# The two openings of a four-stage Flamingo block: another order of requests, folds, conversions and first tile

## The chip, the cores and the metric

The kernel runs on one core of one Trainium2 chip. Its engines are TensorE (PE, matrix products), VectorE (DVE), ScalarE (ACT), GpSimd (POOL) and SyncE (SP), which here issues nearly all transfers. The metric is the device time of one execution in microseconds (us). Before the change the median of three runs is 1373.46 us (1373.07 to 1375.33). All rows below come from one profiled execution, which took 1375.52 us, with a span of 1373.7 us from its first instruction to its last.

## What is computed

The reference applies four residual stages to x, four batches of 512 tokens of 256 numbers, with a context of 1601 rows of 256 per batch:

```
x = x + tanh(g_xattn[0]) * _L0_xattn_ref(_layernorm(x), ctx_1024, Wq_c, bq_c, Wk_s, ...)   # both ways, gated
x = x + tanh(g_ffn[0])   * _L0_ffn_ref(_layernorm(x), router_w, up_w, down_w)              # 8 experts, top 4
x = x + tanh(g_xattn[1]) * _L1_xattn_ref(_layernorm(x), ctx_1024, Wq, bq, Wk, bk, ...)     # plain cross attention
x = x + tanh(g_ffn[1])   * _L1_ffn_ref(_layernorm(x), gate_w, gate_b, w1, b1, w2, b2)      # 8 experts, top 2
```

An attention stage computes `scores = (x @ Wq.T + bq) @ (ctx @ Wk.T + bk).T * scale`, a softmax over the context, and the product with the values. The kernel never forms the keys. It multiplies the two weight matrices once ("fold": Wq.T @ Wk), so that queries go straight against the raw context; the biases become a column that is added to the queries (`offset`) and a row (`pull_row`) whose product with the normalized x gives one number per token (`rcol`), which joins the softmax's bias.

## The kernel before, in words

Every fp32 operand of a large product is split into a high and a low part (`_hi`, `_lo`), and a product is three matmuls, high by high, high by low and low by high (`three`, L431 to L434). For data that comes from memory, `convert` makes the two: one engine rounds a copy (`high_part`), then DVE subtracts it from the original (`low_part`); `who` says which engine takes the high part. A piece of context or weights waits in a staging slot until its low part is made, and only then can SP ask for the next piece in that slot (`fetch`). What TensorE puts into a PSUM bank leaves it in the same two steps, on ACT (`act_high`, L565) and on DVE (`dve_low`, L572).

The program is written engine by engine, in five functions a stage, and the order of calls in them is the order of instructions. Engines meet only at semaphores. SP's queue is in order as well: a request behind one that waits is not made. The change touches the openings of the two attention stages, layer 0 at the start of the span and layer 1 at about 840 us. The steps of an opening are:

- SP asks for the small constants, for x of batch 0, for the first weights piece `("w", 0, 0)`, then for four pieces of context columns (`cc`), the second weights piece, four pieces of context rows (`cr`) and the third weights piece (`sync_attention_0`).
- DVE measures x (`vector_measure`, L655 to L662), POOL takes the power (L668, L671), ACT applies it (`scalar_apply`, L690) and TensorE turns the normalized rows into columns (`tensor_turn_x`, L705).
- TensorE folds the weights in one piece: 12 matmuls for the product and 16 of two columns each for the bias columns (`tensor_fold`, L757), and in layer 0 one more (L762).
- TensorE makes the queries of batch 0, 12 matmuls of 512 columns (`tensor_first_queries`), and the pull row (`tensor_pull_row`, L792).
- TensorE makes the scores of the first tile of 128 tokens, 24 matmuls of 402 columns (`tensor_first_scores`); DVE takes their maximum in two halves (L971, L973) and makes the bias (L984), ACT takes the exponential (L1000). In that wait TensorE multiplies another pair of weights (`tensor_fold_back` in layer 0, `tensor_fold_output` in layer 1) and then turns the exponentials (L1027). Then it scores the second tile, and the regular loop over tiles begins.

PSUM has eight banks. Banks 0 to 3 hold scores, 4 to 6 are a ring (`gen`) from which each result takes the next one as soon as what it held last has been read, and 7 collects the mixed values (`mix_bank`). `gen.lend` gives a name to a bank outside the ring.

## Time and profile before

| | before |
|---|---|
| median of three runs | 1373.46 us (1373.07 to 1375.33) |
| the profiled execution | 1375.52 us |
| its span | 1373.7 us |
| TensorE busy | 1316.8 us, 96% of the span |
| VectorE / ScalarE / GpSimd busy | 57% / 54% / 35% |
| mean granted TensorE clock | 0.985 of full speed |

A row of the timeline gives the start, the duration, the engine with its line, the operation, what it writes and reads, the count of merged instructions and, in brackets, how long the engine stood idle before it and what ended that.
### The profile page before, as it was taken

How to read it: one execution, taken by the hardware profiler on the slowest of the kernel's cores; microseconds unless marked ns; L12 is line 12 of the kernel's file. 1: busy time of each engine (PE TensorE's matmuls, PEld its weight loads, DVE VectorE, ACT ScalarE, POOL GpSimd, SP SyncE). 2: the span in 40 equal slices, each digit the busy share in tenths (PEclk: the TensorE clock that was granted, in tenths of full speed). 3: DMA queues.
4: the chain of work that ended last, by engine and by line, in shares of the span. 5: the costliest groups of instructions: out<-in, count | busy, mean ns of one | idle time of the engine just before them, and what ended most of it. 6: DMA issues, size and time to landing. Idle time of an engine off the chain costs nothing. (4 is left out here: it accounts for less than half of the span.)

```text
span 1373.7 us, 25412 instructions
## 1 busy us (share of the span) xinstructions
PE 1316.8 (96%) x9798; PEld 1235.8 (90%) x9798; DVE 779.8 (57%) x1738; ACT 735.2 (54%) x1405; POOL 482.7 (35%) x378
## 2 busy tenths in 40 slices
PE   5999999999989999999999998999999999999996
PEld 5987969879669999999999998999999889999996
DVE  6566786785773535445445234576776865356322
ACT  5365465555545556555555554455554645666644
POOL 0101001000026646556556543120210256677533
PEclk9999999999989999999999999999999999999998
DMA  7102031220335536445353334031212276564322
GB/s 248 41 12 93 21 126 47 68 93 1 101 105 137 151 54 154 117 89 147 73 139 64 53 61 125 0 126 51 83 36 93 78 228 167 111 167 110 55 46 41
DMA packets 73676, 127.49 MB, mean 93 GB/s; under 512 B 7952, under 2 KB 53664, under 8 KB 73504
## 3 DMA queue, kind: packets, MB, share of 16 engines
q1 hardware_dynamic: 46816, 81.92, 18.1%
q0 software_dynamic: 26688, 43.34, 16.8%
q8 instruction: 100, 1.64, 0.5%
q14 instruction: 72, 0.59, 0.1%
HBM read 100.44 MB, written 24.79 MB: 91 GB/s over the span
## 5 line engine op out<-in xcount | busy, mean ns | idle before, releaser
L2622 DVE TENSOR_TENSOR m_hidden_lo<-m_act_out,m_hidden_hi 128x512 fp32r<-128x512 f32 x224 | 154.8, 692 | 351.8 <-ACT m_hidden_hi L2551 308.3
L434 PE MATMUL banks<-m_down_hi,m_hidden_hi 128*128 128x256 f32 x896 | 259.0, 289 | 1.2 <-DVE m_hidden_lo L2622 0.8
L434 PE MATMUL banks<-m_down_lo,m_hidden_hi 128*128 128x256 f32 x896 | 255.2, 285 | 0.0
L434 PE MATMUL banks<-m_down_hi,m_hidden_lo 128*128 128x256 f32 x896 | 255.2, 285 | 0.0
L434 PE MATMUL banks<-m_xt_hi,m_up_hi 128*128 128x256 f32 x640 | 184.1, 288 | 2.1 <-issue 2.1
L434 PE MATMUL banks<-m_xt_hi,m_up_lo 128*128 128x256 f32 x640 | 180.7, 282 | 0.0
L434 PE MATMUL banks<-m_xt_lo,m_up_hi 128*128 128x256 f32 x640 | 180.6, 282 | 0.0
L434 PEld LDWEIGHTS banks<-m_down_hi,m_hidden_hi 128*128 128x128 f32 x896 | 171.7, 192 | 5.8 <-DVE m_hidden_lo L2622 1.5
L434 PEld LDWEIGHTS banks<-m_down_lo,m_hidden_hi 128*128 128x128 f32 x896 | 171.6, 192 | 0.0
L434 PEld LDWEIGHTS banks<-m_down_hi,m_hidden_lo 128*128 128x128 f32 x896 | 171.5, 191 | 0.0
L2707 POOL DMA_INDIRECT m_other_block<-rows,list_i x84 | 94.8, 1129 | 153.8 <-DVE list_i L1606 88.4
L2551 ACT ACTIVATE m_hidden_hi<-m_act_out 128x512 fp32r<-128x512 f32 x224 | 141.7, 633 | 7.1
L2727 POOL DMA_INDIRECT residual<-m_y,list_i x56 | 96.0, 1714 | 103.3 <-ACT m_y L2533 87.3
L434 PEld LDWEIGHTS banks<-m_xt_hi,m_up_hi 128*128 128x128 f32 x640 | 122.0, 191 | 2.5 <-issue 2.5
L434 PEld LDWEIGHTS banks<-m_xt_lo,m_up_hi 128*128 128x128 f32 x640 | 122.0, 191 | 0.1
L434 PEld LDWEIGHTS banks<-m_xt_hi,m_up_lo 128*128 128x128 f32 x640 | 121.9, 191 | 0.0
L2543 ACT ACTIVATE m_act_out<-banks 128x512 f32<-128x512 f32 x144 | 86.0, 598 | 52.3 <-PE banks L434 47.8
L434 PE MATMUL banks<-a_ctx_rows_hi,a_probs_t_hi 128*128 128x256 f32 x384 | 109.6, 286 | 0.0
L434 PE MATMUL banks<-a_ctx_rows_lo,a_probs_t_hi 128*128 128x256 f32 x384 | 108.1, 282 | 0.0
L434 PE MATMUL banks<-a_ctx_rows_hi,a_probs_t_lo 128*128 128x256 f32 x384 | 108.1, 281 | 0.0
L1000 ACT ACTIVATE a_probs<-banks,nbias 128x1206 f32<-128x1206 f32 x32 | 40.7, 1271 | 98.6 <-DVE nbias L984 98.3
L668 POOL TENSOR_TENSOR norm_out_rstd<-norm_out_rstd,minus_half 128x4 f32<-128x4 f32 x8 | 11.2, 1406 | 231.8 <-DVE norm_out_rstd L662 231.8
(390 smaller groups left out, 3421.7 us busy)
## 6 DMA issues: line engine op xcount, KB each, us to landing
stage<-in_up SPq DMA_DIRECT2D x22, 512.0 KB
stage<-in_down SPq DMA_DIRECT2D x21, 512.0 KB
stage<-in_ctx_rows SPq DMA_DIRECT2D x20, 512.0 KB
stage<-in_ctx_cols SPq DMA_DIRECT2D x24, 402.0 KB
m_stage<-in_down SPq DMA_DIRECT2D x10, 512.0 KB
m_stage<-in_up SPq DMA_DIRECT2D x9, 512.0 KB
rows<-xn SPq DMA_DIRECT2D x8, 528.0 KB, 3.3
stage<-in_ctx_picked SPq DMA_DIRECT2D x8, 512.0 KB
```

What stands on the lines that cost most here:

```text
L434: mm = q.e.matmul(dst, a, b, start=first and n == 0, stop=last and n == 2, skip_group_check=True)
L668: q.e.tensor_tensor(r, r, minus_half[:, :], ALU.pow).then_inc(*powers.mark((which, layer, b, "power")))
L1000: q.e.activation(p[:, 0:full].rearrange("p (c w) -> p c w", w=CW), ps[:, 0:CHUNKS - 1, 0:CW], ACT.Exp, bias=nbias[:, i:i + 1], scale=SCALE ...
L2543: q.e.activation(a, src, gelu[0]).then_inc(*activated.mark((layer, n, h)))
L2551: q.e.activation(m.hidden[h][0], a, ACT.Copy).then_inc(*hidden_hi.mark((layer, n, h)))
L2622: q.e.tensor_tensor(lo, m.act[(n * HP + h) % ACTS], f32(hi), ALU.subtract).then_inc(*hidden_lo.mark((layer, n, h)))
L2707: q.e.indirect_dma_start(out=g[:, i, :], out_offset=None, in_=rows_d[layer][0:known, :], in_offset=bass.IndirectOffsetOnAxis(ap=list_i[:, ...
L2727: q.e.indirect_dma_start(out=acc_d[layer], out_offset=bass.IndirectOffsetOnAxis(ap=at, axis=0), in_=m.y[:, i, :], in_offset=None, compute_ ...
```

## The change

In layer 0's opening SP asks for x first, then the first weights, then the constants, and waits until x is there before it asks for the context. ACT and DVE take the weights ahead of the constants. DVE also makes the high part of the first context piece. The fold is split: high by high before the low part exists, then the bias columns of one side (`n` = 1), then the other products, then the turning of x, then the columns of the other side. Its results and the turned x stand in banks 0 to 3. TensorE multiplies constants (`keep_warm`, results unused) 32 times at the start and 5 times ahead of the queries. In both layers the queries are made one half after the other, the pull row stands in the middle of the first scores, and on DVE the first maximum stands ahead of other work: of three of the four `vector_bias` tiles, in layer 0 of the low parts of the context rows, in layer 1 of the measure of batch 1, whose apply on ACT moves too. The results of `tensor_fold_back` and `tensor_fold_output` that took a bank of the ring for a bias now stand in `mix_bank`, for which `tensor_mix` of layer 1 has one more wait.

```diff
+        def keep_warm(q, n):
+            q.wait_ge(*powers.of("ones"))
+            for _ in range(n):
+                q.e.matmul(mix_bank[:, 0:2 * P], shared[0][:, 0:P], shared[0][:, 0:2 * P], start=True, stop=True,
+                           skip_group_check=True)
...
             if kind in ("cc", "cr"):
+                if (kind, *n) == ("cc", 0, 0, 0, 0):
+                    return "d", "d"
...
-                if (name, layer, b) == ("xl", 1, 0):
+                if (name, b) == ("xl", 0):
                     bank = gen.lend(use, ps[:, 2 + k, :])
...
+        def tensor_fold_columns(q, layer, n):
+            _, cb = fold_banks(layer)
+            b_, w = ((names[layer][0], WK), (names[layer][1], WQ))[n]
+            q.wait_ge(*ready(("w", layer, 0)))
+            q.wait_ge(*set_up.of("pair"))
...
+        def tensor_fold_products(q, layer, parts):
+            mb, _ = fold_banks(layer)
             for m in range(KD):
                 for k in range(KD):
+                    for a, b in parts:
+                        mm = q.e.matmul(mb[:, m * D:(m + 1) * D], wt(layer, WQ, k, m * P)[a], wt(layer, WK, k, 0, D)[b],
...
-        def tensor_first_queries(q, layer):
...
         def tensor_first_scores(q, layer):
...
+                if k == 0:
+                    tensor_pull_row(q, layer)
...
         def tensor_mix(q, layer, b, i):
...
+                q.wait_ge(*x_out.of("fold_bo"))
...
         def sync_attention_0(q):
             first = context(0, 0)
+            sync_x(q, 0, 0)
+            fetch(q, ("w", 0, 0), slots_0)
             sync_start(q)
-            sync_x(q, 0, 0)
-            for piece in [("w", 0, 0), *first[0:4], ("w", 0, 1), *first[4:8], ("w", 0, 2)]:
+            q.wait_ge(*x_in[0].of(0, 0))
+            for piece in [*first[0:4], ("w", 0, 1), *first[4:8], ("w", 0, 2)]:
...
         def tensor_attention_0(q):
-            tensor_fold(q, 0)
+            keep_warm(q, 32)
+            q.wait_ge(*hi_act.of(("w", 0, 0)))
+            tensor_fold_products(q, 0, ((0, 0),))
+            q.wait_ge(*ready(("w", 0, 0)))
+            tensor_fold_columns(q, 0, 1)
+            tensor_fold_products(q, 0, ((0, 1), (1, 0)))
             tensor_turn_x(q, "xl", 0, 0)
+            tensor_fold_columns(q, 0, 0)
+            keep_warm(q, 5)
             tensor_queries(q, 0, 0)
-            tensor_pull_row(q, 0)
...
         def scalar_attention_0(q):
+            convert(q, "a", [("w", 0, 0)])
             scalar_start(q)
-            convert(q, "a", [("w", 0, 0)])
             scalar_apply(q, "in", 0, 0)
-            convert(q, "a", first[0:3])
             scalar_fold(q, 0)
             scalar_turn_x(q, "xl", 0, 0)
-            convert(q, "a", [first[3], ("w", 0, 1), first[4]])
-            scalar_queries(q, 0, 0)
+            convert(q, "a", first[1:3])
+            scalar_queries(q, 0, 0, [first[3:4], [("w", 0, 1)]])
             scalar_pull_row(q, 0)
-            convert(q, "a", first[5:8])
+            convert(q, "a", first[4:8])
...
         def vector_attention_0(q):
-            vector_start(q)
             vector_measure(q, "in", 0, 0)
             convert(q, "d", [("w", 0, 0)])
-            convert(q, "d", pieces[0:3])
+            vector_start(q)
+            convert(q, "d", pieces[0:1])
             vector_fold(q, 0)
             vector_turn_x(q, "xl", 0, 0)
-            convert(q, "d", [pieces[3], ("w", 0, 1), pieces[4]])
-            vector_queries(q, 0, 0)
-            vector_bias(q, 0, 0)
-            convert(q, "d", pieces[5:8])
+            vector_fold_columns(q, 0)
+            convert(q, "d", pieces[1:3])
+            vector_queries(q, 0, 0, [pieces[3:4], [("w", 0, 1)]])
+            vector_bias(q, 0, 0, range(1))
...
+                    if b == 0 and i == 1:
+                        convert(q, "d", context(0, 0)[4:6])
                     if i < TT:
                         vector_scores(q, 0, b, i)
+                    if b == 0 and i == 1:
+                        convert(q, "d", context(0, 0)[6:8])
...
         def tensor_attention_1(q):
             tensor_turn_x(q, "xl", 1, 0)
-            tensor_fold(q, 1)
-            tensor_pull_row(q, 1)
+            tensor_fold_columns(q, 1, 1)
+            tensor_fold_products(q, 1, ((0, 0), (0, 1), (1, 0)))
+            tensor_fold_columns(q, 1, 0)
             tensor_queries(q, 1, 0)
...
         def scalar_attention_1(q):
...
+                if t == 1:
+                    scalar_apply(q, "in", 1, 1)
...
         def vector_attention_1(q):
             vector_turn_x(q, "xl", 1, 0)
             vector_fold(q, 1)
+            vector_fold_columns(q, 1)
             vector_queries(q, 1, 0)
-            vector_bias(q, 1, 0)
+            vector_bias(q, 1, 0, range(1))
             vector_wide(q)
-            vector_measure(q, "in", 1, 1)
...
                     vector_turn_probs(q, 1, *of_tile(t - 1))
+                if t == 1:
+                    vector_measure(q, "in", 1, 1)
...
```

Three places show what moves. The first is VectorE at the very start of the program; before it stood as follows (`small_pair` is the split of the constants that the bias columns need, `norm_in_*` the measure of x).

```order
L598 TENSOR_SCALAR half_bg<-small 128x2
L600 TENSOR_SCALAR small<-small,tanh_g 128x256
L603 TENSOR_TENSOR dots<-small 128x2 x2
L604 CAST small_pair<-small 128x46
L606 TENSOR_TENSOR small_pair<-small,small_pair 128x46
L655 BN_STATS norm_in_stats<-a_x 128x6 x4
L658 BN_AGGR norm_in_moments<-norm_in_stats 128x2 x4
L661 TENSOR_SCALAR norm_in_shift<-norm_in_moments 128x4
L662 TENSOR_SCALAR norm_in_rstd<-norm_in_moments 128x4
L544 TENSOR_TENSOR a_weights_lo<-stage,a_weights_hi 128x1024
```

And now, on the same engine:

```order
L664 BN_STATS norm_in_stats<-a_x 128x6 x4
L667 BN_AGGR norm_in_moments<-norm_in_stats 128x2 x4
L670 TENSOR_SCALAR norm_in_shift<-norm_in_moments 128x4
L671 TENSOR_SCALAR norm_in_rstd<-norm_in_moments 128x4
L553 TENSOR_TENSOR a_weights_lo<-stage,a_weights_hi 128x1024
L607 TENSOR_SCALAR half_bg<-small 128x2
L609 TENSOR_SCALAR small<-small,tanh_g 128x256
L612 TENSOR_TENSOR dots<-small 128x2 x2
L613 CAST small_pair<-small 128x46
L615 TENSOR_TENSOR small_pair<-small,small_pair 128x46
L547 CAST a_ctx_cols_hi<-stage 128x804
L553 TENSOR_TENSOR a_ctx_cols_lo<-stage,a_ctx_cols_hi 128x804
```

The measure and the weights have moved ahead of the constants. The second place is VectorE around the first maximum of layer 0; before (`peak` and `top` are its two halves, `nbias` what the exponential waits for):

```order
L544 TENSOR_TENSOR a_ctx_rows_lo<-stage,a_ctx_rows_hi 128x1024 x2
L544 TENSOR_TENSOR a_ctx_rows_lo<-xn,a_ctx_rows_hi 128x256
L971 TENSOR_REDUCE peak<-banks 128x1
L973 TENSOR_REDUCE top<-banks 128x1
L975 SCALAR_TENSOR_TENSOR top<-top,peak,rcol 128x1
L984 TENSOR_SCALAR nbias<-rcol,top 128x1
```

And now:

```order
L910 ISA a_probs,rcol<-a_probs,a_pull_row,fold_cols 128x256
L910 ISA rcol 128x1
L967 TENSOR_REDUCE peak<-banks 128x1
L969 TENSOR_REDUCE top<-banks 128x1
L971 SCALAR_TENSOR_TENSOR top<-top,peak,rcol 128x1
L980 TENSOR_SCALAR nbias<-rcol,top 128x1
L910 ISA a_probs,rcol<-a_probs,a_pull_row,fold_cols 128x256
```

One tile of the bias stands ahead of the maximum and three behind it, and the context rows' low parts have gone behind the first turned exponentials. The third place is VectorE in layer 1, from the last steps ahead of the first maximum to the second tile's; before (`a_bv_wide` belongs to the output's bias, `norm_in_*` is batch 1's measure):

```order
L1396 CAST a_bv_wide_hi<-small_pair 128x256
L1396 CAST a_bv_wide_lo<-small_pair 128x256
L655 BN_STATS norm_in_stats<-a_x 128x6 x4
L658 BN_AGGR norm_in_moments<-norm_in_stats 128x2 x4
L661 TENSOR_SCALAR norm_in_shift<-norm_in_moments 128x4
L662 TENSOR_SCALAR norm_in_rstd<-norm_in_moments 128x4
L971 TENSOR_REDUCE peak<-banks 128x1
```

And now, from the two instructions that follow the first maximum and the bias tiles:

```order
L581 TENSOR_TENSOR a_weights_lo<-banks,a_weights_hi 128x512
L1405 SCALAR_TENSOR_TENSOR small<-banks,tanh_g,small 128x256
L581 TENSOR_TENSOR a_probs_t_lo<-banks,a_probs_t_hi 128x512 x2
L581 TENSOR_TENSOR a_probs_t_tail_lo<-banks,a_probs_t_tail_hi 65x128
L581 TENSOR_TENSOR a_probs_t_lo<-banks,a_probs_t_hi 128x512
L664 BN_STATS norm_in_stats<-a_x 128x6 x4
L667 BN_AGGR norm_in_moments<-norm_in_stats 128x2 x4
L670 TENSOR_SCALAR norm_in_shift<-norm_in_moments 128x4
L671 TENSOR_SCALAR norm_in_rstd<-norm_in_moments 128x4
L975 TENSOR_REDUCE top<-banks 128x1
```

Batch 1's measure has moved from ahead of the first maximum to behind the last of the first tile's turned exponentials.

## Rows read from the trace of the kernel before

**Rows 1.** The page, busy time, share of the span and count of TensorE.
```profile
PE 1316.8 (96%) x9798; PEld 1235.8 (90%) x9798; DVE 779.8 (57%) x1738; ACT 735.2 (54%) x1405; POOL 482.7 (35%) x378
```

**Rows 2.** Table of windows, two stretches of layer 0 (columns as told above).
```profile
0.00:10.68 10.68, 0.00 (x1) 0.00 (x1) 4.72 (x18) 3.86 (x6) 1.68 (x8) 1.00 0.82 287
...
40.00:100.00 60.00, 60.00 (x388) 54.96 (x387) 37.84 (x98) 30.93 (x68) 3.62 (x3) 1.00 0.05 15
```

**Rows 3.** Timeline, layer 0's opening up to the first scores.
```profile
3.63 0.17 DVE L598 TENSOR_SCALAR half_bg<-small 128x2 f32<-128x2 f32 x1 [2.22 <-DMA small<-in_small]
...
5.30 1.41 DVE L655 BATCH_NORM_STATS2 norm_in_stats<-a_x 128x6 f32<-128x256 f32 x4 [0.60 <-DMA a_x<-in_x]
...
8.31 1.06 ACT L536 ACTIVATE a_weights_hi<-stage 128x1024 fp32r<-128x1024 f32 x1 [4.47 <-DMA stage<-in_aw]
...
9.40 1.23 DVE L544 TENSOR_TENSOR a_weights_lo<-stage,a_weights_hi 128x1024 fp32r<-128x1024 f32 x1 [2.00 <-ACT a_weights_hi L536]
...
10.68 0.58 PE L434 MATMUL banks<-a_weights_hi 128*128 128x256 f32 x1 [10.68 <-DVE a_weights_lo L544]
...
16.43 0.60 ACT L565 ACTIVATE a_xl_hi<-banks 128x512 fp32r<-128x512 f32 x1
16.64 0.69 DVE L572 TENSOR_TENSOR a_weights_lo<-banks,a_weights_hi 128x512 fp32r<-128x512 f32 x1 [0.53 <-ACT a_weights_hi L565]
...
17.98 0.79 PE L434 MATMUL banks<-a_xl_hi,a_weights_hi 128*128 128x512 f32 x1
...
22.05 0.39 PE L434 MATMUL banks<-a_xl_hi,a_weights_lo 128*128 128x512 f32 x1
...
23.70 0.45 PE L434 MATMUL banks<-a_ctx_cols_hi,a_cols_hi 128*128 128x402 f32 x1 [0.81 <-DVE a_cols_lo L574]
```

**Rows 4.** Table of windows, the transfers at the start.
```profile
1.00:5.00 4.00, 0.00 (x0) 0.00 (x0) 1.38 (x7) 1.22 (x2) 0.16 (x2) 1.00 0.77 254
...
5.00:10.00 5.00, 0.00 (x0) 0.00 (x0) 2.63 (x11) 1.69 (x3) 1.25 (x2) 1.00 0.98 351
```

**Rows 5.** Timeline, layer 0 from the first maximum to the end of the second tile's scores.
```profile
26.21 2.36 DVE L544 TENSOR_TENSOR a_ctx_rows_lo<-stage,a_ctx_rows_hi 128x1024 fp32r<-128x1024 f32 x2
...
28.82 0.99 DVE L971 TENSOR_REDUCE peak<-banks 128x1 f32<-128x804 f32 x1
...
31.25 1.27 ACT L1000 ACTIVATE a_probs<-banks,nbias 128x1206 f32<-128x1206 f32 x1 [5.60 <-DVE nbias L984]
...
32.66 0.66 PE L1027 MATMUL banks<-small,a_probs 128*128 128x128 f32 x4 [1.18 <-ACT a_probs L1000]
...
34.45 1.93 PE L1027 MATMUL banks<-small,a_probs 128*128 128x128 f32 x9 [1.13 <-DVE a_weights_lo L572]
...
41.49 0.39 PE L434 MATMUL banks<-a_xl_hi,a_weights_hi 128*128 128x512 f32 x1
```

**Rows 6.** Table of windows, TensorE's granted clock in two single microseconds.
```profile
18.00:19.00 1.00, 1.00 (x5) 0.81 (x3) 0.09 (x1) 0.72 (x2) 0.00 (x0) 0.50 0.07 26
...
862.00:863.00 1.00, 1.00 (x5) 0.99 (x4) 0.86 (x2) 1.00 (x4) 1.00 (x2) 0.50 0.00 0
```

**Rows 7.** Timeline, layer 1's opening.
```profile
850.00 0.42 PE L434 MATMUL banks<-a_ctx_cols_hi,a_cols_hi 128*128 128x402 f32 x1 [1.01 <-DVE a_cols_lo L574]
...
852.82 1.40 DVE L655 BATCH_NORM_STATS2 norm_in_stats<-a_x 128x6 f32<-128x256 f32 x4
...
855.00 1.04 POOL L668 TENSOR_TENSOR norm_in_rstd<-norm_in_rstd,minus_half 128x4 f32<-128x4 f32 x1 [9.88 <-DVE norm_in_rstd L662]
...
856.13 0.20 POOL L671 TENSOR_TENSOR norm_in_shift<-norm_in_shift,norm_in_rstd 128x4 f32<-128x4 f32 x1
...
857.25 1.27 ACT L1000 ACTIVATE a_probs<-banks,nbias 128x1206 f32<-128x1206 f32 x1 [6.23 <-DVE nbias L984]
...
859.55 2.08 ACT L690 ACTIVATE a_x_in<-a_x,norm_in_shift,norm_in_rstd 128x256 f32<-128x256 f32 x4
...
867.49 1.04 PE L705 MATMUL banks<-small,a_x_in 128*128 128x128 f32 x8
```

More of the change, by code:

```diff
@@ L732, in vector_turn_x, with fold_banks @@
                 dve_low(q, use, to[1][:, k, :], gen.of(use), to[0][:, k, :])
[L736 removed]
+        def fold_banks(layer):
+            return gen.lend(("fold", layer), ps[:, 0, :]), gen.lend(("fold_cols", layer), ps[:, 1, :])
+        def tensor_fold_columns(q, layer, n):
+            _, cb = fold_banks(layer)
+            b_, w = ((names[layer][0], WK), (names[layer][1], WQ))[n]
             q.wait_ge(*ready(("w", layer, 0)))
             q.wait_ge(*set_up.of("pair"))
[L739 to L745 removed]
+            for m in range(KD):
+                at = 2 * (n * KD + m)
+                for k in range(KD):
+                    for h, part in enumerate(wt(layer, w, k, m * P)):
+                        mm = q.e.matmul(cb[:, at:at + 2], part, both(b_, k), start=n == 1 and m + k + h == 0, stop=k == KD - 1,
+                                        skip_group_check=True)
+            if n == 0 and layer == 0:
+                q.wait_ge(*powers.of("ones"))
+                mm = q.e.matmul(cb[:, 4 * KD:6 * KD], ones_f, dots[:, :, :].rearrange("p l k -> p (l k)"), start=False,
+                                stop=True, skip_group_check=True)
+            if n == 0:
+                mm.then_inc(*folded.mark(("columns", layer)))
@@ L746, in tensor_fold @@
+        def tensor_fold_products(q, layer, parts):
+            mb, _ = fold_banks(layer)
             for m in range(KD):
                 for k in range(KD):
-                    mm = three(q, mb[:, m * D:(m + 1) * D], wt(layer, WQ, k, m * P), wt(layer, WK, k, 0, D),
-                               m == 0 and k == 0, k == KD - 1)
-            mm.then_inc(*folded.mark(("products", layer)))
-            bq, bk, _ = names[layer]
-            n = 0
-            for b_, w in ((bq, WK), (bk, WQ)):
-                for m in range(KD):
-                    for k in range(KD):
-                        for h, part in enumerate(wt(layer, w, k, m * P)):
-                            mm = q.e.matmul(cb[:, 2 * n:2 * n + 2], part, both(b_, k), start=n + k + h == 0, stop=k == KD - 1,
-                                            skip_group_check=True)
-                    n += 1
@@ L766, in scalar_fold @@
+            if parts[-1] != (0, 0):
+                mm.then_inc(*folded.mark(("products", layer)))
         def scalar_fold(q, layer):
-            q.wait_ge(*folded.of("columns", layer))
+            q.wait_ge(*folded.of("products", layer))
             act_high(q, ("fold", layer), ops[layer].weights[0][:, 0:KD * D], gen.of(("fold", layer)))
@@ L912, in vector_bias @@
                 q.wait_ge(*turned_probs.of(0, b - 1, TT - 1, 2))
-            for i in range(TT):
+            for i in tiles:
                 product = rows[:, i, :] if layer else a0.probs[1][:, TT * D:(TT + 1) * D]
```

68 lines of the change are left out of this document (20 added, 48 removed).

## The prediction, on record before the changed kernel ran

> **What bounds the kernel now.** I read the page first: TensorE is busy 96% of the span and no other engine over 57% [rows 1]. So only time in which TensorE stands, or runs at half clock, can be won. The windows say where: it does nothing until 10.68, and from 40 to 100 us it never stands [rows 2]. The timeline of the opening gives the chain. x is there at 5.30 and the first weights at 8.31, where ACT had stood 4.47 us for them; their high part takes 1.06 and their low part 1.23, and the first matmul starts at 10.68. The queries start at 17.98, the scores at 23.70 [rows 3]. Then DVE is late: the scores' last matmul is about over at 28.3, but the maximum starts at 28.82 behind the context rows' low parts, and the exponential at 31.25. TensorE waits 1.18 and 1.13 us and reaches the end of the second tile's scores at 41.49 [rows 5]. Behind that point TensorE is full, so a lead won there stays until the end. At three places in the two openings the granted clock is 0.50; two of them have a row [rows 6]. Layer 1 has the same chain in small: waits of 1.01 us ahead of the scores, the exponential at 857.25, the second batch's turning at 867.49 [rows 7].
>
> **Layer 0, to the fold.** The context is no longer asked for before x has landed, and the constants go last. By 8.31, when the weights were there, the transfers had moved about 1.0 MB to 5.00 and 0.351 x 3.31 = 1.16 MB since, some 2.1 MB in all [rows 4]. Constants, x and weights are 0.31, 0.52 and 0.52 MB, together 1.36, so 0.8 MB of context had been mixed in. Without it, at those rates, 1.36 MB are through at about 6.2. I put the weights at 6.0, x at 4.6 (from 5.30, less the constants ahead of it), the constants at 6.5. For the weights the bounds are 5.1 (x and weights alone at 0.35 MB a us) and 8.31.
>
> The Trainium skill says in "DMA: Bandwidth & Descriptors", section on queues, rings and completion order, that descriptors of one issuer are consumed in ring order on each engine. By it alone the context behind the weights could not hold them up, and only the constants' 0.31 MB, 0.95 us, would be saved: weights at 7.3, the third case below. The rows speak against so strict an order, since 0.8 MB from behind the weights had been moved when they landed.
>
> From 6.0: high part to 7.1, low part to 8.3. The constants' block of seven small instructions now stands behind it on DVE; before it ran from 3.63 to 4.70 (the 0.60 us of idle ahead of 5.30) [rows 3], 1.1 us, so the bias columns can start at 9.4. The measure (2.1 us from x), POOL's two steps and ACT's four applies end at 10.2, which is in time. The 4 high by high products lie in the wait. Then 8 columns and 8 products. From the queries I take the pace: 11 steps in 22.05 less 17.98, of which 3.1 us at 0.50, give 0.23 us for 512 columns at full clock, so 0.12 for 256 and as much for a narrow one: 1.9 us, products done at 11.3. Turning x takes 1.04 [rows 7], the other 9 narrow matmuls and 5 constant ones some 1.7: 14.0. Beside that ACT makes three high parts at 0.60 and DVE three low ones at 0.69 [rows 3], the last at 14.1. Queries start at 14.2, against 17.98.
>
> **Layer 0, to the second tile.** The first half of the queries is done at 15.7. DVE's order is low part of x, bias columns, two context pieces (1 us each), first half (17.1), third piece, second half (19.0). TensorE starts the scores at 17.2 against 23.70, runs 12 of them in 2.2 us, the pull row in 0.7 and waits for nothing in the other 12: end 22.2. DVE takes one bias tile and both halves of the maximum, 2 us, and is done at 23.8. ACT has four context rows' high parts in front of the exponential, about 3.5 us from 20.6, the pull row's end: 24.1. So the exponential starts at 24.1 and not at 31.25, 7.2 us earlier, about half of it from DVE's order. TensorE's other fold ends at 25.4 and the first exponentials are there at 25.4, which removes the 1.18. Of the 1.13 some 0.5 stays: the ring now stands so that the last turned group waits for the fold's low part, on DVE at 27.3 behind three bias tiles (1.6 us). Second tile's scores from 27.9, 24 at 0.183: 32.3 against 41.49. That is 9.2 us, 1 us of it the half clock after 34.45 that no longer falls.
>
> What was moved behind that has cover. The context rows' low parts, 3.6 us of DVE by the row of 2.36 for two [rows 5], lie beside the second tile's scores and are done at 36.3, before the first mixing needs the last at about 38. The pick that SP asks for behind them is issued at about 36 instead of 28.6, and needed at 42.
>
> **The clock.** Before, TensorE ran at half clock from 17.9 to 21.1, after two short waits within narrow work [rows 6, 3]. Now it stands from about 7.7 to 9.4 and has 8 narrow matmuls behind. I count one such stretch, from about 9.4: the columns and products take 1.7 us more, of which 0.5 is absorbed by DVE's list before the scores. Layer 0 gives 9.2 less 1.2, so 8.0. The bounds of this term are 0 and about 2.4 (two stretches). The Trainium skill, "TensorE: Matmul & The Clock Gate", Part 1, says that the clock starts low and falls again in idle time. By that the 32 constant matmuls, over at about 6.4, would be spent before the work begins, which is the 1.2 that I count; if they held, the sum would be 9.2.
>
> **Layer 1.** The pull row (0.7 us) and half of the narrow matmuls (8 at 0.12) leave the path to the queries, of which about 0.9 us comes through, since the low part of the fold still has to be made. And the queries' first half is ready 1.4 us before the second, so the scores start at 848.2 against 850.00 [rows 7], and end, with the pull row within, at 853.3. The measure (852.82 to 854.9) no longer stands before the maximum; the exponential starts at 855.1 against 857.25: 2.1 us. The measure now comes after the first tile's turned groups. DVE has then three bias tiles, two results of the other fold and four groups in front, to 860.7; measure 2.1 (862.8), POOL from 855.00 to 856.33 in the old trace, so 1.3 and 0.1 of handing over (864.3), apply 2.08 [rows 7]: 866.5. TensorE turns this x behind the second tile's scores, which end at 863.4. It waits 3 us, a wait that before was 0, and goes on at 866.5 against 867.49. Behind the turning instruction stand the first mixing and everything else of TensorE. The gain is 1.0, not 4. A wait of 3 us then brings half clock to the mixing, 1.6 us more; the old half clock (862 to 864) cost the second tile about as much but that is within the 867.49. Sum for layer 1: 0.6 us slower, with bounds of 1.5 slower and 2.0 faster (both waits shorter, clock kept).
>
> **Sum.** 8.0 less 0.6 is 7.4 us. On the profiled execution, 1375.52 us with 1.8 of it around the span, that is a span of 1366.3 and 1368.1 us. The median lies 2.1 under that execution, so I predict 1366.1 us. A difference of 0.2%, 2.7 us, is about what can be told from none.
>
> **Rivals.**
> Everything holds: the constant matmuls keep the clock, and layer 1's wait doesn't throttle. 9.2 and 1.0: 1363.3, and with the weights at 5.1 instead of 6.0, 1362.4. For it: the wait of 0.81 at 23.70 brought no half clock. Against it: waits of 1.18 and 1.13 did. Chance 0.17.
>
> The weights come little earlier, at 7.3: all of layer 0 hangs on them, since the constants' block waits behind their low part on DVE. 7.4 less 1.3: 1367.4; at 8.31, 1368.4, and with a second half clock stretch 1369.6. For it: x is in rows of 1 KB and may be slow. Chance 0.20.
>
> No change to be measured: two throttled stretches, late weights, and layer 1 at its lower bound leave 1 to 2.7 us, about 1371.5. Against it: 2 us of DVE's order at the first maximum depend on none of that. Chance 0.07.
>
> Slower than before: SP's queue. The pick of batch 0 now waits until the third context rows piece is low, behind the second tile's maximum, and DVE's list holds its copy ahead of the next turned groups, on which TensorE's mixing hangs. It is asked for at 36 and due at 42. Each us beyond is paid, and it decides from a landing at about 49.5, where all 7.4 are gone; at 53 the kernel is at 1377. The longest time from request to landing in the old opening is from about 1.6 to 8.31, 6.7 us, with 2 MB beside it [rows 3, 4], so 43 is the likely worst. Chance 0.03.
>
> **Chances.** Forecast (gain 5 to 9.5) 0.53. Faster by over 0.2%: 0.53, 0.17 and 0.20, and a little of the fourth, 0.91; within 0.2%, 0.06; slower, 0.03. The forecast's own range is 1364 to 1368.5; with half of the first rival and most of the second, 1362 to 1370.
>
> **What will show it.** Weights' high part at about 6 and the fold's second group at 9.4; queries near 14 to 15.5; scores near 17 to 18.5; the exponential near 24 to 25.5; back keys near 32 to 34 in place of 41.49. In layer 1 the exponential near 855 and, the riskiest point, TensorE idle for 2 to 3 us ahead of the turning of x, on the apply. I am wrong if the constants land so late that ACT's tanh holds DVE, if TensorE has new waits between 40 and 100, or if layer 1's turning doesn't wait.

## The result and the profile after

The changed kernel takes 1370.43 us (median of 20, 1366.29 to 1375.68) beside 1374.55 us for the kernel before in the same session (20, 1371.36 to 1379.81): ratio 0.9972, 95% interval 0.996 to 0.9983, so 0.28% or some 4 us faster. The forecast was 7.4 us faster, between 5 and 9.5, and its time of 1366.1, with a range up to 1370, lies too low. Of these 4.3 us, 1.1 is the base: the forecast started from 1373.46, the median of three, and the kernel before had 1374.55 in the session of the comparison. The other 3.3 are gain that didn't come. The profiled execution took 1369.34 us, span 1367.5, against 1375.52 and 1373.7.

The opening of layer 0 did what was forecast. Page and timeline of the kernel after (columns as in [rows 1] and [rows 3]):

```profile
PE 1314.8 (96%) x9835; PEld 1234.6 (90%) x9835; DVE 780.3 (57%) x1739; ACT 736.5 (54%) x1404; POOL 481.8 (35%) x378
```

```profile
4.82 1.40 DVE L664 BATCH_NORM_STATS2 norm_in_stats<-a_x 128x6 f32<-128x256 f32 x4 [3.41 <-DMA a_x<-in_x]
...
6.12 1.06 ACT L545 ACTIVATE a_weights_hi<-stage 128x1024 fp32r<-128x1024 f32 x1 [4.10 <-DMA stage<-in_aw]
...
9.39 0.24 PE L759 MATMUL banks<-small_pair,a_weights_hi 128*128 128x2 f32 x1 [1.23 <-DVE small_pair L615]
...
12.04 1.90 PE L714 MATMUL banks<-small,a_probs 128*128 128x128 f32 x8
...
15.35 0.50 PE L434 MATMUL banks<-a_xl_hi,a_weights_hi 128*128 128x512 f32 x1
...
18.65 0.45 PE L434 MATMUL banks<-a_ctx_cols_hi,a_cols_hi 128*128 128x402 f32 x1 [0.25 <-DVE a_cols_lo L583]
...
25.31 1.27 ACT L996 ACTIVATE a_probs<-banks,nbias 128x1206 f32<-128x1206 f32 x1 [0.19 <-DVE nbias L980]
...
28.51 0.66 PE L1023 MATMUL banks<-small,a_probs 128*128 128x128 f32 x4 [0.58 <-DVE a_weights_lo L581]
...
33.39 0.39 PE L434 MATMUL banks<-a_xl_hi,a_weights_hi 128*128 128x512 f32 x1
```

The weights are used from 6.12 instead of 8.31 [rows 3], the exponential starts at 25.31 instead of 31.25, and the second tile's scores are over at 33.39 instead of 41.49 [rows 5]: a lead of 8.10 us, where 8.0 was forecast. Windows of the same kernel, to set beside [rows 2] and [rows 6]; the second and fourth lie in stretches of half clock:

```profile
0.00:10.28 10.28, 7.83 (x45) 5.92 (x45) 5.53 (x20) 4.19 (x7) 1.84 (x8) 1.00 0.80 270
10.40:13.70 3.30, 3.30 (x18) 3.30 (x17) 1.06 (x2) 1.37 (x3) 0.00 (x0) 0.50 1.00 360
...
40.00:100.00 60.00, 59.75 (x370) 51.83 (x369) 39.67 (x99) 32.44 (x68) 3.62 (x3) 1.00 0.20 63
860.40:863.60 3.20, 3.20 (x17) 3.20 (x16) 1.52 (x4) 2.04 (x6) 1.14 (x1) 0.50 0.00 0
```

From 40 to 100 us TensorE stays all but full (59.75 of 60 us), so the pick of batch 0, which SP asked for at 37.02 instead of 28.60, held nothing up. Layer 1's opening has the wait that was forecast, 2.88 us on the normalised rows (forecast 3), with half clock behind it. Its rows beside [rows 7]:

```profile
848.36 1.27 ACT L996 ACTIVATE a_probs<-banks,nbias 128x1206 f32<-128x1206 f32 x1 [2.09 <-DVE nbias L980]
...
853.80 1.39 DVE L664 BATCH_NORM_STATS2 norm_in_stats<-a_x 128x6 f32<-128x256 f32 x4
...
859.51 1.27 PE L714 MATMUL banks<-small,a_x_in 128*128 128x128 f32 x8 [2.88 <-ACT a_x_in L699]
```

Layer 1's first turned rows start at 833.42 instead of 840.27, 6.85 us earlier. With these added back, the exponential stands at 855.2 and the turning at 866.4, where 855.1 and 866.5 were forecast.

The missing time is in a place of which the prediction says nothing, the experts of layer 0, which the change doesn't touch. TensorE's timeline there, after:

```profile
714.44 0.28 PE L434 MATMUL banks<-m_xt_hi,m_up_lo 128*128 128x256 f32 x1
715.95 0.35 PE L434 MATMUL banks<-m_down_hi,m_hidden_hi 128*128 128x256 f32 x1 [1.23 <-DVE m_hidden_lo L2636]
...
717.09 0.28 PE L434 MATMUL banks<-m_down_hi,m_hidden_hi 128*128 128x256 f32 x1
719.12 0.38 PE L434 MATMUL banks<-m_down_lo,m_hidden_hi 128*128 128x256 f32 x1 [1.75 <-issue]
```

A stream in which a matmul starts each 0.12 us stops for 1.51 us, makes ten matmuls and stops for 2.03. The first stop is put down to DVE's low part of the hidden values, but in a kernel without the stop (after_no_warm below) the same matmul starts at 717.61, ahead of the low part that DVE starts at 717.66; the changed kernel's counterpart of that one started at 714.61, so what this matmul needs had long been done. The second is "issue", a wait for nothing that the profile shows. Shortly behind it, a window from 720.5 to 723.7 has the clock at 0.50. The window of the second stop stands ahead of it here:

```profile
717.30:719.10 1.80, 0.07 (x1) 0.00 (x0) 1.43 (x2) 1.28 (x2) 0.00 (x0) 1.00 0.30 80
720.50:723.70 3.20, 3.20 (x17) 3.20 (x17) 0.00 (x0) 0.00 (x0) 2.29 (x4) 0.50 0.31 85
```

The stops take 3.3 us beyond the usual spacing, and 3.4 us at half clock cost half of that, 1.7: together 5.0.

### The profile page after: what moved, and what is told of

Read it like the earlier page. It is cut to its first block and busy times, and to the rows that moved or that the text cites. A ratio compares the mean times of both kernels' runs of the same rounds, so it can differ in the third digit from the quotient of the medians.

```text
span 1367.5 us, 25484 instructions
## 1 busy us (share of the span) xinstructions
PE 1314.8 (96%) x9835; PEld 1234.6 (90%) x9835; DVE 780.3 (57%) x1739; ACT 736.5 (54%) x1404; POOL 481.8 (35%) x378
## 3 DMA queue, kind: packets, MB, share of 16 engines
q8 instruction: 100, 1.64, 0.5%
## 5 line engine op out<-in xcount | busy, mean ns | idle before, releaser
L2721 POOL DMA_INDIRECT m_other_block<-rows,list_i x84 | 91.9, 1094 | 149.6 <-DVE list_i L1602 88.4
L2721 POOL DMA_INDIRECT xn<-rows,list_i x60 | 66.4, 1107 | 63.6 <-DVE list_i L1755 36.1
```

The costliest lines, as they stand in the source:

```text
L2721: q.e.indirect_dma_start(out=g[:, i, :], out_offset=None, in_=rows_d[layer][0:known, :], in_offset=bass.IndirectOffsetOnAxis(ap=list_i[:, ...
```

## The experiments

In all 16 runs "stretch E" is the time from the first down projection of layer 0's experts to the first turned rows of layer 1, and "back keys" is the start of the first matmul behind the second tile's scores, the row of 33.39 above (41.49 before). Both are read from the one profiled execution of a kernel, "median us" from all its executions. Ratios are to the kernel before on the same chip.

**The two halves apart.** First the kernel before once more, the change in layer 0's opening alone, that in layer 1's alone, and the whole. Theory A: the openings give a fixed gain and the rest is chance. B: the stretches of half clock in the openings fall differently in each execution. C: what is won early is given back in the expert stages. before_again is the kernel before, unchanged; after_again is the changed kernel, unchanged. layer0_only keeps the old calls in layer 1, layer1_only the old ones in layer 0, in the main:

```diff
 # layer0_only, in tensor_attention_1 of the changed kernel
-            tensor_fold_columns(q, 1, 1)
-            tensor_fold_products(q, 1, ((0, 0), (0, 1), (1, 0)))
-            tensor_fold_columns(q, 1, 0)
-            tensor_queries(q, 1, 0)
+            tensor_fold_old(q, 1)
+            tensor_pull_row(q, 1)
+            tensor_first_queries_old(q, 1)
 # layer1_only: the reverse, in the kernel before
```

> The kernel before, once more, for the spread of one and the same program. Theory A (the openings give the same 7.6 us in every execution; what else differs between two executions is chance in the expert stages): its attention stages repeat to 0.5 us between executions, the expert stages differ by 2 to 4 us. Theory B (half clock stretches fall differently in the openings of each execution): the time to the second tile's last score differs from 41.3 by 1 us or more. Ratio to the kernel before 0.998 to 1.002 by either.

> The change in layer 0's opening alone; layer 1's opening as before. Theory A and the prediction's own steps: second tile's scores end at 33 to 34 instead of 41.3, 7.5 to 8.5 us kept to the end of the first attention, and, since layer 1 as changed costs 0.5, about 0.5 us faster than the full change: ratio 0.994. Theory B: 5 to 8, as the clock falls. Theory C (an earlier start is given back in the expert stages): the lead is there at 380 us and smaller by 3 us at 840 us, ratio 0.997.

> The change in layer 1's opening alone; layer 0's opening as before. Theory A and the prediction: exponential of the first tile 2 us earlier, TensorE then waits about 3 us for the second batch's apply, sum 0.5 us slower, ratio 1.000 to 1.0005. Theory C: no difference either. Rival: the opening loses 3 us or more in most executions, which would explain what is missing; ratio 1.002.

> The full change once more. Theory A: the lead at the second tile and behind layer 1's opening repeats (about 8.1, and 0.5 lost in layer 1), the rest by chance; ratio 0.9945 to 0.997. Theory B: the lead at the second tile is 5 to 8. Theory C: between 380 and 840 us, or between 1095 us and the end, it loses 3 us against the kernel before in this pair too.

| kernel | median us | ratio (95%) | back keys | stretch E |
|---|---|---|---|---|
| before_again | 1376.38 | 0.9998 (0.998 to 1.0015) | 41.25 | 430.0 |
| layer0_only | 1372.78 | 0.9976 (0.996 to 0.9993) | 33.27 | 437.0 |
| layer1_only | 1374.47 | 0.9991 (0.9976 to 1.0007) | 41.21 | 430.1 |
| after_again | 1371.32 | 0.9965 (0.9947 to 0.9983) | 37.54 | 436.2 |

Stretch E of the first pair of profiles is 432.3 before and 435.6 after. All three kernels with layer 0's change lose some 5 us in it at one place, and none of the others has this stop: C, with a place. The length of E alone wouldn't show it, since the first profile of the kernel before is 2.3 us longer than its repeat without such a stop. Layer 1's half alone can't be told from no change; in the profiles, from the first turned rows to the first down projection of layer 1's experts, it takes 263.7 against 263.1 us. That is the 0.6 of the forecast, but eleven profiles with this same layer 1 take from 263.3 to 265.2 us there, so it is no confirmation. B holds for the changed kernel: in after_again the opening had 10.2 us of half clock instead of 3.4, and the back keys' lead was half as large. Its windows:

```profile
11.00:21.00 10.00, 10.00 (x40) 8.69 (x39) 5.17 (x8) 4.76 (x7) 0.00 (x0) 0.50 0.63 227
20.00:23.00 3.00, 3.00 (x14) 2.67 (x14) 2.37 (x3) 2.07 (x3) 0.00 (x0) 0.80 0.23 28
```

**Is it the number of matmuls ahead?** The new theory, C': the 37 constant matmuls push the rest of TensorE's program along, and that makes the stop. Rival D: being earlier against the transfers makes it. The pad function issues n fp16 matmuls of two columns on constants; 32 of them take 1.01 us.

```diff
 # before_37_small, in the kernel before
         def tensor_attention_0(q):
+            pad(q, 37)
             tensor_fold(q, 0)
 # after_no_warm, in the changed kernel
-            keep_warm(q, 32)
...
-            keep_warm(q, 5)
 # after_37_small: keep_warm of two columns instead of 256
-  q.e.matmul(mix_bank[:, 0:2 * P], shared[0][:, 0:P], shared[0][:, 0:2 * P], ...
+  q.e.matmul(mix_bank[:, 0:2], shared[0][:, 0:P], shared[0][:, 0:2], ...
```

> The kernel before with 37 matmuls of two columns each put at the head of TensorE's program, where it waits for its first weights anyway. Nothing else moves. Theory C' (the kernels with the change in layer 0 lose some 5 us between the matmuls at 711 and 728 us because 37 more instructions shift what TensorE's instruction fetch meets there): the stretch from the first down projection to the first turned rows of layer 1 grows from 430-432 us to 435-437, with a wait of about 2.5 us on nothing inside a stream of matmuls near 733 us and a half-clock stretch behind it, and the time is 3 to 5 us above before (ratio 1.002 to 1.004). Rival D (the loss there comes from work being 9 us earlier against the transfers): the stretch stays at 430-432 us and the time is before's within 0.1%.

> The changed kernel without both rows of constant matmuls (32 and 5). Theory C': without them the program is as long as before's, the loss near 715-725 us goes, and the stretch from the first down projection to layer 1's first turned rows is 430-432 us instead of 435.6-437; against that the opening of layer 0 runs its products and turns wholly at half clock and may lose up to 2 us: time 2 to 4 us below the changed kernel, about 1367. Rival D: the stretch stays at 436 us, and the time is the changed kernel's or up to 2 us above it (1371 to 1373).

> The changed kernel with its 37 constant matmuls two columns wide instead of 256: the program's length is the changed kernel's, their work is gone. Theory C': the stretch from the first down projection to layer 1's first turned rows is 435-437 us, as in the changed kernel, while in the kernel without the 37 it is 430-432. Rival D: both the same. In both theories the back keys' lead tells what the constant matmuls give the clock: the same as the kernel without them, 33.4 us if they give nothing, 34 to 36 us if they do.

| kernel | median us | ratio (95%) | back keys | stretch E | stop at |
|---|---|---|---|---|---|
| before_37_small | 1380.39 | 1.0027 (1.0011 to 1.0044) | 43.18 | 432.4 | 677, 680 |
| after_no_warm | 1366.02 | 0.9933 (0.9919 to 0.9947) | 35.97 | 429.3 | none |
| after_37_small | 1371.67 | 0.9975 (0.9955 to 0.9996) | 34.15 | 435.8 | 717, 721 |

D falls. Thirty-seven matmuls of two columns, which do nothing and lie in a wait, give the kernel before the same stop at another time: 3.4 us there against its repeat, with no half clock behind it. Three parts of the expectation missed: the half clock, the place, which is 677 and not near 733, and the stretch, which is 432.4 us and not 435 to 437, no longer than in the first profile of the kernel before. It is the stop itself and the median that tell. Taking the 37 away takes the stop away and makes the kernel 5.65 us faster than with 37 small ones on the same chip. Before_37_small:

```profile
677.04 0.35 PE L434 MATMUL banks<-m_down_hi,m_hidden_hi 128*128 128x256 f32 x1 [1.28 <-DVE m_hidden_lo L2630]
...
680.14 0.39 PE L434 MATMUL banks<-m_down_lo,m_hidden_hi 128*128 128x256 f32 x1 [1.68 <-issue]
```

And after_no_warm, at the matmuls at which the changed kernel stops, start after start 0.12 us apart:

```profile
717.49 0.28 PE L434 MATMUL banks<-m_xt_hi,m_up_lo 128*128 128x256 f32 x1
717.61 0.28 PE L434 MATMUL banks<-m_down_hi,m_hidden_hi 128*128 128x256 f32 x1
...
718.68 0.28 PE L434 MATMUL banks<-m_down_hi,m_hidden_hi 128*128 128x256 f32 x1
718.80 0.29 PE L434 MATMUL banks<-m_down_lo,m_hidden_hi 128*128 128x256 f32 x1
```

**Batch 1's measure in layer 1, earlier.** The wait of 2.88 us comes from it.

```diff
 # after_measure_early; ACT's apply goes back to t == 0 as well
-                if t == 1:
-                    vector_measure(q, "in", 1, 1)
...
                 if t == 0:
+                    vector_measure(q, "in", 1, 1)
                     vector_bias(q, 1, 0, range(1, TT))
```

> The changed kernel with batch 1's measure and normalised rows in layer 1 put right behind the first maximum's bias instead of one tile later. Theory: the 2.9 us wait of batch 1's turned rows in layer 1 goes, and with it the half clock behind it (about 1.7 us), so that the first down projection of layer 1's experts comes 3 to 4.5 us earlier after the first turned rows (262.5 instead of 263.5-264 is the smallest sign), time 1367 to 1369. Rival: the wait is replaced by another (the maximum of tile 1 or the exponentials of tile 0, pushed back by the measure on VectorE), and the time is the changed kernel's within 1 us.

Measured 1368.35 us, ratio 0.9953 (0.9934 to 0.9971), against 0.9975 for after_37_small beside it. The 2.88 is gone, and a wait of 1.46 us on the turned groups' low part stands earlier; from the first turned rows to the experts' first down projection it takes 261.8 instead of 263.5 us.

```profile
852.96 0.91 PE L1023 MATMUL banks<-small,a_probs 128*128 128x128 f32 x4 [1.46 <-DVE a_weights_lo L581]
```

**More of each.** Fewer constant matmuls; both gains together; SP not holding the context back; the 37 small ones behind the experts of layer 0 instead of ahead.

```diff
 # after_24_warm, in the changed kernel
-            keep_warm(q, 32)
+            keep_warm(q, 24)
...
-            keep_warm(q, 5)
 # after_no_warm_early: after_no_warm with the edit of after_measure_early
 # after_no_warm_no_hold, in after_no_warm's sync_attention_0
-            q.wait_ge(*x_in[0].of(0, 0))
 # before_37_small_late, in the kernel before
         def tensor_attention_1(q):
+            pad(q, 37)
```

> The changed kernel with 24 constant matmuls of 256 columns in the first wait and none in the second, 24 more matmuls than before instead of 37. Theory C' (the stall sits where the program's layout puts it): the stall near 719 us moves to another place or goes; if it goes, the time is 1364 to 1367, as without constant matmuls or up to 2.5 us better for the opening at full clock; if it only moves, 1370. Rival (any constant matmuls at the start bring the 5 us loss at that place): 1370 and the stall at the same matmul.

> The changed kernel without constant matmuls and with batch 1's measure in layer 1 put right behind the first maximum. If the two gains are apart, as the theory of two separate places has it: 1.7 us below the kernel without constant matmuls, so about 1364.3 beside 1366. Rival: the measure's place is worth nothing by itself (its 1369.1 in the profile against 1369.3 of the changed kernel), and the time is 1366 within 0.7.

> The kernel without constant matmuls, and SP doesn't wait for x before it asks for the context. The prediction's term for the first weights (2.2 us earlier, of which 1.7 to 2.2 reach the first exponentials): if holding the context back is what brings them, x lands later than 4.8 us and the weights at 7.5 to 8.3 instead of 6.1, and the back keys come 1.5 to 2.2 us later than 35.97, time about 1368. Rival: asking for x and the weights first is enough, the back keys stay at 36.0 within 0.3 and the time is 1366.

> The kernel before with the 37 small matmuls at the head of layer 1, behind the experts of layer 0, where TensorE waits little. They cost 37 times 0.06 to 0.1 us themselves, 2 to 3 us if nothing hides them. Theory C' (a stall comes from instructions that stand ahead of it): nothing changes ahead of 837 us, the stretch from the first down projection to layer 1's first turned rows is 430 us with no stall in it. Rival (the program's total length decides): a stall in that stretch as in the kernel with the 37 at its head (432.4 us).

| kernel | median us | ratio (95%) | back keys | stretch E | stop at |
|---|---|---|---|---|---|
| after_24_warm | 1370.81 | 0.9972 (0.9958 to 0.9987) | 36.81 | 434.6 | 767, 770 |
| after_no_warm_early | 1366.98 | 0.994 (0.9917 to 0.9963) | 34.24 | 429.5 | none |
| after_no_warm_no_hold | 1366.74 | 0.9938 (0.9916 to 0.9961) | 34.06 | 429.4 | none |
| before_37_small_late | 1376.30 | 1.0011 (0.9994 to 1.0028) | 42.90 | 430.7 | none |

Thirteen matmuls fewer move the stop by one expert (719 to 770), and what stands behind the place doesn't matter. Both are as C' has it. With the measure early the gain of 1.7 us isn't seen in the median on top of the other; my expectation of two gains that add up isn't borne out within the interval. The profiles show the gain in its place, 263.4 against 265.1 us to the experts' first down projection, but the stretch behind that, to the end, is 272.7 against 267.3 us, for a reason that I haven't followed. The hold is worth nothing: without it the weights are used at the same time. The back keys were expected at 36.0 within 0.3 and came at 34.06, as in after_no_warm_early, which has the hold (34.24); what differs there is TensorE's pace at the start, told below.

```profile
6.05 1.06 ACT L545 ACTIVATE a_weights_hi<-stage 128x1024 fp32r<-128x1024 f32 x1 [4.04 <-DMA stage<-in_aw]
```

**Which shifts are bad, and can the constant matmuls stay?** In all these kernels the stop is at the same kind of place: TensorE has just jumped, behind an expert's fourth block, into the copy of the last 48 down projections that the branch on the expert's count selects. Counted in the built program, each expert's code is 1136 matmuls and 59 other instructions; with a weight load for each matmul that makes 2331, which is 9 times 256 and 27. Thirteen matmuls are 26 instructions, about the same, so a rule modulo 256 suggested itself. The page of the kernel after lists instruction transfers in pieces of 16 KB:

```profile
q8 instruction: 100, 1.64, 0.5%
```

That is 100 pieces and 1.64 MB, and no row says for which engines. The page counts 25484 instructions, about 255 for each of these pieces. I took a piece as 256 instructions, an estimate: no row shows an instruction's size.

```diff
 # no_warm_12_small, _64_small, _128_small, in after_no_warm
         def tensor_attention_0(q):
+            pad(q, 12)        # 64, 128
 # after_91_small, in the changed kernel
+            pad(q, 91)
             keep_warm(q, 32)
```

> The kernel without constant matmuls, and 128 matmuls of two columns at TensorE's head, where it waits for the weights (32 of them took 1.01 us, so 4 us of its 7.2 us wait). Each is a weight load and a matmul, so the program behind them moves by 256 instructions. Rule by pieces of 256: no stall at a jump in the experts of layer 0, stretch from the first down projection to layer 1's turned rows 429.3 us, time 1366. Rival (absolute place or any shift): a stall like that with 24 or 37, stretch 434 to 436, time 1370.

> As before with 64 small matmuls, a shift of 128 instructions. Rule by pieces of 256 with a band of bad places: since 24 and 37 (48 and 74 instructions) both hit one expert each, and the experts' jump targets stand 27 instructions further on in the pieces from one expert to the next, 128 should again hit one, an earlier one than 37 did: a stall near 530 to 640 us, time about 1370. Rival: no stall, 1366.

> As before with 12 small matmuls, a shift of 24 instructions. From 37 to 24 the stall moved one expert later (719 to 767 us); 12 fewer again would put it one more expert later, at about 815 us, if there is an expert left whose jump is of that kind; else none. Time 1370 with the stall, 1366 without.

> The changed kernel with its 37 constant matmuls of 256 columns, and 91 small ones ahead of them, so that the program's shift is 256 instructions. Rule by pieces of 256: the stall near 719 us goes although the constant matmuls stay: stretch 429.3, time about 1366 (the opening's half clock as in the changed kernel). Rival: stall there or elsewhere, 1370.

| kernel | median us | ratio (95%) | back keys | stretch E | stop at |
|---|---|---|---|---|---|
| no_warm_128_small | 1365.32 | 0.9939 (0.9919 to 0.9959) | 37.40 | 429.4 | none |
| no_warm_64_small | 1363.09 | 0.9911 (0.9886 to 0.9935) | 35.77 | 429.4 | none |
| no_warm_12_small | 1372.60 | 0.999 (0.9975 to 1.0006) | 35.78 | 432.9 | 767, 770 |
| after_91_small | 1364.75 | 0.9928 (0.9904 to 0.9952) | 32.84 | 429.0 | none |

Both kernels moved by 256 instructions have no stop in layer 0's experts, as the rule says; after_91_small does all the work of the changed kernel and 91 matmuls more, and is faster than it (0.9928 against 0.9972). The other two miss: 12 stops at 767 like 24, not one expert later, and 64 doesn't stop at all. Counted from the start of the built program, the jump's target lies at 250, 20, 21 and 253 modulo 256 where it stops (before_37_small, after, after_24_warm, no_warm_12_small), but other experts of four blocks at 249 (after), 250 (after_24_warm) and 21 (before_37_small) go through without one. So the place modulo 256 bears on it and isn't all of it. The row of no_warm_12_small:

```profile
769.82 0.39 PE L434 MATMUL banks<-m_down_lo,m_hidden_hi 128*128 128x256 f32 x1 [1.67 <-issue]
```

One more stop of this kind is in nearly every kernel, near the end of layer 1's experts, after:

```profile
1317.83 0.55 PE L434 MATMUL banks<-turned_hi,m_up_hi 128*128 128x256 f32 x1 [2.34 <-issue]
```

It was 2.2 to 3.1 us in every profile but that of no_warm_64_small, which has no stop of over 0.7 us on "issue" and the lowest median, 1363.09. That is of four executions, and its interval overlaps those of after_91_small and no_warm_128_small, so it isn't shown to be the best.

## Why the prediction was wrong

**TensorE's start and DVE's order, right.** "The exponential near 24 to 25.5", "back keys near 32 to 34": 25.31 and 33.39. The bias columns, forecast to start at 9.4, started at 9.39. The layer 0 term was 8.0 and measured 8.10; layer0_only and after_measure_early have the back keys at 33.27 and 33.35 as well, but after_again and after_24_warm at 37.54 and 36.81, by the clock (below), and after_91_small at 32.84: against the repeat's 41.25 the term is 3.7 to 8.4, from one execution to another.

**The weights at 6.0, right, for another reason than the one given.** The prediction let the context slow the weights and had the hold on SP free them. They came at 6.12 with the hold and at 6.05 without, so asking for x and weights first does it. The Trainium skill, "DMA: Bandwidth & Descriptors", section on queues, rings and completion order, has descriptors of one issuer consumed in ring order on each DMA engine; the run without the hold agrees (6.05, with the context behind). An order on each engine leaves room for context on engines that are done with their weights, so the 0.8 MB that had moved before don't speak against it, as the prediction had it. The time of 7.3 that the prediction worked out by that rule was wrong in its price: it took off 0.95 us, the constants' 0.31 MB at the mean rate, and asking for them last brought the weights 2.26 us earlier (8.31 to 6.05). What the other 1.3 us are isn't shown. (By the prediction's own rates the 1.36 MB are through at 6.0 and not at 6.2, which changes nothing behind it.)

**The clock in the opening, half right.** One stretch of 3.4 us came, as counted, in three of the six profiles with wide constant matmuls; in two (after_again, after_24_warm) it was 10.2 us with another of 3.4 near 31, and in after_91_small there was none. In the seven profiles without wide ones the opening has none but one of 3.4 us at 30.8 (no_warm_128_small). TensorE starts slow there instead. The timeline of after_no_warm in its queries:

```profile
17.17 0.63 PE L434 MATMUL banks<-a_xl_lo,a_weights_hi 128*128 128x512 f32 x1
17.60 0.63 PE L434 MATMUL banks<-a_xl_hi,a_weights_lo 128*128 128x512 f32 x1
...
20.66 0.40 PE L434 MATMUL banks<-a_xl_lo,a_weights_hi 128*128 128x512 f32 x1
20.89 0.40 PE L434 MATMUL banks<-a_xl_hi,a_weights_lo 128*128 128x512 f32 x1
```

Starts are 0.43 us apart to 20.2 and 0.23 behind, yet the windows give a clock of 1.00 for both: at the start of the program a 1.00 in that column doesn't tell the pace here. The kernel before is the same, and the prediction, which went by the column, didn't see it. Its matmuls of two columns start 0.21 us apart to 14.1 and 0.11 behind:

```profile
13.69 0.35 PE L757 MATMUL banks<-small_pair,a_weights_hi 128*128 128x2 f32 x1
13.90 0.35 PE L757 MATMUL banks<-small_pair,a_weights_lo 128*128 128x2 f32 x1
...
14.41 0.25 PE L757 MATMUL banks<-small_pair,a_weights_hi 128*128 128x2 f32 x1
14.53 0.25 PE L757 MATMUL banks<-small_pair,a_weights_lo 128*128 128x2 f32 x1
```

This slow start ends near 14 us in some profiles and near 20 in others, and the back keys go with it: 34.06 to 34.24 in the three of the seven where it ends near 14, 35.77 to 37.40 in the four where it ends near 20. Back keys came at 34.06 to 37.40 in those seven (mean 35.3) and at 32.84 to 37.54 in the six (mean 34.5), so the wide ones bought about 0.8 us, less than the spread of either.

**"Behind that point TensorE is full, so a lead won there stays until the end": the step that failed.** Against the repeat of the kernel before, the changed kernel's lead is 7.9 us at the back keys and 9.4 up to 711 us (it grew, in pieces that I haven't followed), and 4.4 at 728 us. Those 5 us went in one place, in TensorE's own instruction stream, because the change puts 37 matmuls more ahead of the experts. The prediction counted them with the clock alone, as work in a wait; as instructions they cost 5.65 us by after_37_small against after_no_warm. None of the rivals had this mechanism. With it taken out (after_no_warm) the ratio is 0.9933, a gain of 9.2 us, and with all the change's work and 91 small matmuls more (after_91_small) it is 0.9928; the 7.4 forecast were 0.9946. By these medians the sum was also some 2 us too low elsewhere (the interval of after_no_warm allows from nothing to about 4), and by luck that hid a part of the stop.

**Layer 1, the mechanism right, the sum not shown.** Forecast a wait of 3 us and a net loss of 0.6: the wait was 2.88, and the steps came where they were forecast. The 0.6 between layer1_only and before_again agrees by luck as far as can be told: profiles with the same layer 1 differ by more, and the medians (1374.47 against 1376.38) can't tell it from nothing.

**Open.** What TensorE waits for in these stops isn't shown outright. It isn't a tensor: what the matmul reads was there. The transfers of the kernel after from 714.5 to 719.1 us (queue, kind: packets, MB, share of 16 engines) have few pieces of instructions, and no row says for which engine:

```profile
q0 software_dynamic: 190, 0.35, 32.2%
q14 instruction: 3, 0.02, 1.7%
q8 instruction: 1, 0.02, 1.5%
```

The times of these pieces in the traces say more. In the kernel after, pieces of 16 KB on q8 land at 714.40 and at 717.76, and TensorE starts again at 715.95 and 719.12, 1.55 and 1.36 us behind them. In all eight profiles with the stop the first restart comes 1.52 to 1.55 us behind the landing of such a piece and the second 1.24 to 1.51. The 18 profiles have 118 other jumps into the last down projections of one of layer 0's first seven experts, without a stop, and none has a landing between 0.3 and 1.7 us ahead of it. So a wait for the code behind the jump, asked for too late, fits the place, the ten matmuls between the two stops and the restarts. It stays an inference, since no row gives a piece's engine, and why only some jumps are hit is open: at most of the others a piece is asked for about 1 us ahead as well, and TensorE doesn't wait.

Layer 1's experts are open too. From their first down projection to the end it takes between 266.5 and 273.5 us in the 18 profiles, 7 us of scatter of which only the stop near 1318 has been looked into.

## What to carry to other kernels

Filler instructions aren't free because the engine is idle when they run: they move all code behind them, and in a long program with branches a jump can then stall the engine that bounds it, here for 3 us and some half clock. When a change gains in its own place and the total doesn't follow, compare the lead instruction by instruction along the bounding engine, look for "issue" in a stream that had none, and test with fillers that do nothing: a kernel that is timed at one layout only is known to the 5 to 10 us that the layout was worth here.

## What the hardware showed that I had not expected

The same program and the same work but for two-column matmuls at the head gave 1363.1, 1365.3, 1366.0 and 1372.6 us (64, 128, 0 and 12 of them; all but the third beside one another on one chip): up to 0.7% by the place of the code alone. The stop in layer 0's experts and the one near the end make about 6 of these 9.5 us; the rest isn't explained. TensorE's granted clock in the opening differs between executions of one kernel, 3.4 us against 10.2 us at 0.50, which moved the back keys from 33.39 to 37.54. The kernel before repeated its own within 0.3 us in three profiles (41.21 to 41.49), but with the same opening in before_37_small_late, whose slow start lasted to 22 us instead of 14, they came at 42.90. Over the 20 executions of the changed kernel the mean clock runs from 0.984 to 0.991; the fastest, 1366.29, has 0.991 and the slowest, 1375.68, has 0.984.
